# A two-part load of image 0's modes, ring loads held at two seams, and a reordered last image in a Fourier layer kernel

## The chip, the cores and the metric

The kernel runs on one core of a Trainium2 chip. The metric is the device time of one execution in microseconds (us). The program is unrolled for TensorE (PE), ScalarE (ACT), VectorE (DVE) and GpSimd (POOL); SyncE (SP) issues most of the transfers.

## What is computed

The input x has shape 8 x 256 x 256 x 64 (image, row, column, channel), in fp32, and out = x + layer(groupnorm(x)):

```python
def _L0_conv_ref(x, w0, w1, res_w, res_b):
    res = jnp.einsum('nhwi,io->nhwo', x, res_w) + res_b
    x_ft = jnp.fft.rfft2(jnp.transpose(x, (0, 3, 1, 2)), s=(r, r), norm='ortho')
    blk0 = x_ft[:, :, :m, :m]                       # m = 32
    blk1 = x_ft[:, :, r - m:, :m]
    out0 = jnp.einsum('nixy,xyio->noxy', blk0, W0)  # complex, 64 x 64 channels for each mode
    out1 = jnp.einsum('nixy,xyio->noxy', blk1, W1)
    ...
    y = jnp.fft.irfft2(out_ft, s=(r, r), norm='ortho')
    return jax.nn.silu(jnp.transpose(y, (0, 2, 3, 1)) + res)
```

The group norm has 32 groups of two channels. 64 x 32 modes are kept, and their weights are 64 MiB.

## The kernel before, in words

**Forward.** x is read once for the statistics and the forward transform. It comes in chunks of 1 MiB, each in two transfers, into a ring of eight slots (`ring`, L227). PE transforms along a row (L670), transposes (L686), and transforms along the columns (L699, 32 row pairs of the trace for each of 16 `q`); two sums over partitions for the variance (L654) stand between the `q` of an image. ACT copies PSUM out (L375, L382, L395), and DVE takes statistics (L491) and a chain of small steps that ends in the scale of an image (L518 to L537).

**The first seam.** After the last image's chunks the same ring takes the weights: `load_weights` fills slots 0 to 7 (L259) as their x is used up. PE works meanwhile on the last image's transposes and columns. Then the last scale, the last copies into `spectrum`, and the mixing begins.

**Mixing.** 64 steps, one for each row frequency (L747: 64 matmuls and 64 weight loads in the trace, on one slot). DVE combines the spectrum, and DVE, ACT and POOL each copy blocks. After every second step ACT copies a bank out (L420) and stores it to the DRAM tensor `mixed` (L424), at the rows of its frequencies.

**The second seam.** SP fills the eight slots with x again, now in units of 1 MiB (`load_unit`, L277): slots 0 and 1 after their last mixing step, slot 2 after the modes of image 0 are loaded, the others behind it. POOL loads the modes of image 0 once everything is stored (`load_modes`, L335, two transfers of 512 KiB), adds a correction to mode 0 (L341), copies them into another order (L346), scales the small weights of the residual path (L353) and loads the modes of image 1. PE makes all rows of image 0 from its modes: 16 calls of `along_h_back` (L761, 32 matmuls of the trace each) in eight banks. ACT copies each out (L452).

**Backward.** Eight images of 16 rounds; a round handles one unit of x. In a round PE does: the residual product (`residual`, L774; its four parts with `a == 0` wait for the SiLU of the unit before, since that frees their bank), the first half of the transposes of the unit before (`turn_back`, L797), the row transform (`along_w_back`, L786), the second half of those transposes, and, but for the last image, one `along_h_back` for the next image (L761). ACT applies SiLU (L445, two instructions of a round) and copies rows (L452); DVE transposes x for the next round (L613) and adds the transposed result to x in the slot (L619, four pieces of a unit). SP stores the unit (L282) when its last piece is added, waits for the store of two units before, and loads the unit eight ahead into that slot.

The order of the work on each engine is the order of the code; no planner moves it. The lines around the changed calls:

```python
for s in range(USLOTS):
    sp.wait_ge(mix_done, 4 + KH - 8 + s + 1)
    if s == 2:
        sp.wait_ge(modes_loaded, 32)
    load_unit(s, s)
store_unit(0, 0)
store_unit(1, 1)
```

## Time and profile before

| what | us |
|---|---|
| median of 3 runs (1431.04 to 1432.64) | 1431.26 |
| the profiled execution: its own time | 1431.54 |
| the profiled execution: span | 1429.7 |
| forward transforms, to the first mixing step | 0 to 431.8 |
| mixing | 431.8 to 634.9 |
| second seam, to the first row transform of image 0 | 634.9 to 676.2 |
| backward, images 0 to 6 | 676.2 to 1330.5 |
| backward, image 7, and the end | 1330.5 to 1429.7 |

The stages are read from the timeline of PE: the first and last instruction of each line. The span starts with the first instruction of the program. PE is busy 89% of it, DVE 77%, ACT 41%, POOL 8%. Matmul ends are modelled, so the starts of matmuls are what to compare.

### The profile page before, as it was taken

The page shows a single profiled execution, that of the slowest core. Times are in us where ns is not written, and L with a number is a line of the kernel's source. Part 1 is how long each engine was busy: PE and PEld are TensorE (multiplying, and loading weights), DVE is VectorE, ACT ScalarE, POOL GpSimd, SP SyncE. Part 2 cuts the span into 40 slices and gives each one's busy share as a digit, 9 for nine tenths or more (in the row PEclk, how much of TensorE's full clock was granted, in tenths as well). Part 3 has the DMA queues.
Part 4 walks back from the last instruction along what each step waited for, and adds up shares of the span by engine and source line. Part 5 has one row for each costly group of instructions (what it writes and reads, how often), then busy time and mean ns, then how long its engine had stood idle before and what let it go on. Part 6 is the DMA issues. An engine that isn't in the chain of part 4 may idle for free.

```text
span 1429.7 us, 56817 instructions
## 1 busy us (share of the span) xinstructions
PE 1269.0 (89%) x25666; PEld 845.3 (59%) x25666; DVE 1100.2 (77%) x2148; ACT 590.3 (41%) x844; POOL 114.9 (8%) x124
## 2 busy tenths in 40 slices
PE   4799889989977666756999999999999999999997
PEld 1344444444457666745666666666666666666654
DVE  5899999999856545430788888888878888888886
ACT  1334442443355444423444444444444444444332
POOL 0000000000013222214001001000010010000000
PEclk9999999999998999997999999999999999999999
DMA  9999999999988999977599999999999999999996
GB/s 323 349 349 347 349 346 343 348 347 345 343 254 279 361 364 367 365 242 241 208 361 354 397 367 371 383 345 400 364 364 376 361 379 371 361 364 360 366 373 249
DMA packets 349880, 491.02 MB, mean 343 GB/s; under 512 B 11562, under 2 KB 216394, under 8 KB 349642
## 3 DMA queue, kind: packets, MB, share of 16 engines
q1 hardware_dynamic: 338442, 470.62, 95.6%
q0 software_dynamic: 2496, 8.40, 2.5%
q10 hardware_dynamic: 8704, 8.39, 1.7%
q8 instruction: 202, 3.31, 0.9%
q14 instruction: 36, 0.29, 0.1%
HBM read 344.76 MB, written 142.61 MB: 341 GB/s over the span
## 4 chain that ended last, share of the span: by engine, by line
PE 63%; issue 5%; DMA 1%; ACT 0%; POOL 0%; DVE 0%; DVEq 0%; ACTq 0%; POOLq 0%
PE psum L774 18%; PE psum L786 16%; PE psum L797 10%; PE psum L747 10%; PE psum L761 9%; DMA work<-mixed_modes 0%; POOL work L346 0%; DVE ring L619 0%; DMA mixed_modes<-work 0%; ACT work L431 0%; ACT work L420 0%; ACT work L445 0%; ACT L445 0%; ACT work L430 0%; POOL work L335 0%
## 5 line engine op out<-in xcount | busy, mean ns | idle before, releaser
L619 DVE TENSOR_TENSOR ring<-psum,ring 128x512 f32<-128x512 f32 x512 | 329.2, 685 | 140.8 <-PE psum L797 135.3
L445 ACT ACTIVATE work<-psum 128x1024 f32<-128x1024 f32 x256 | 248.4, 1021 | 390.6 <-PE psum L786 390.5
L491 DVE BATCH_NORM_STATS2 cells<-ring 128x6 f32<-128x256 f32 x1024 | 339.0, 416 | 23.4 <-DMA ring<-x 23.3
L613 DVE STREAM_TRANSPOSE work<-ring 128x2048 f32<-128x2048 f32 x128 | 294.5, 2301 | 44.2 <-PE psum L774 44.2
L670 PE MATMUL psum<-ring,const 64*64 64x512 f32 x2048 | 240.1, 606 | 37.4 <-DMA ring<-x 26.3
L774 PE MATMUL psum<-work,w_cur 32*64 32x512 f32 x4096 | 266.5, 600 | 1.8 <-issue 1.1
L786 PE MATMUL psum<-const,spectrum 64*128 64x256 f32 x2048 | 249.1, 383 | 0.0
L797 PEld LDWEIGHTS psum<-const,work 64*128 64x128 f32 x4096 | 157.5, 139 | 117.2 <-issue 102.7
L786 PEld LDWEIGHTS psum<-const,spectrum 64*128 64x128 f32 x2048 | 185.7, 188 | 20.4 <-issue 0.8
L747 PE MATMUL psum<-ring,work 128*64 128x64 f32 x4096 | 139.3, 232 | 64.3 <-issue 61.2
L797 PE MATMUL psum<-const,work 64*128 64x64 f32 x4096 | 175.1, 225 | 1.5 <-DVE ring L619 1.5
L747 PEld LDWEIGHTS psum<-ring,work 128*64 128x64 f32 x4096 | 135.1, 147 | 68.6 <-issue 68.6
L670 PEld LDWEIGHTS psum<-ring,const 64*64 64x64 f32 x2048 | 79.5, 135 | 155.7 <-issue 124.5
L375 ACT COPY work<-psum 128x512 f32<-128x512 f32 x128 | 69.7, 590 | 219.3 <-PE psum L670 219.3
L761 PE MATMUL psum<-const,work 128*32 128x128 f32 x4096 | 140.7, 281 | 19.6 <-POOL work L346 14.6
L774 PEld LDWEIGHTS psum<-work,w_cur 32*64 32x64 f32 x4096 | 79.4, 131 | 100.7 <-issue 89.5
L761 PEld LDWEIGHTS psum<-const,work 128*32 128x32 f32 x4096 | 109.7, 112 | 28.2 <-issue 20.7
L452 ACT COPY spectrum<-psum 128x512 f32<-128x512 f32 x128 | 74.9, 585 | 67.2 <-PE psum L761 67.1
L593 DVE TENSOR_SCALAR work<-work 32x512 f32<-32x512 f32 x64 | 26.7, 418 | 92.4 <-PE psum L747 92.2
L699 PEld LDWEIGHTS psum<-const,work 128*32 128x32 f32 x4096 | 64.2, 112 | 53.8 <-issue 52.1
L699 PE MATMUL psum<-const,work 128*32 128x65 f32 x4096 | 76.2, 225 | 6.7 <-issue 5.4
L430 ACT COPY work<-work 32x512 f32<-32x512 f32 x64 | 39.5, 618 | 100.3 <-PE psum L747 86.4
(63 smaller groups left out, 530.4 us busy)
## 6 DMA issues: line engine op xcount, KB each, us to landing
ring<-x SPq DMA_DIRECT2D x256, 512.0 KB, 8.7
ring<-x SPq DMA_DIRECT2D x128, 1024.0 KB, 9.9
out<-ring SPq DMA_DIRECT2D x128, 1024.0 KB, 7.1
ring<-w SPq DMA_DIRECT2D x128, 512.0 KB, 8.3
mixed_modes<-work ACTq DMA_DIRECT2D x32, 256.0 KB
work<-mixed_modes POOLq DMA_DIRECT2D x16, 512.0 KB, 10.1
const<-table SPq DMA_DIRECT2D x1, 722.0 KB, 4.3
spare<-table SPq DMA_DIRECT2D x4, 0.0 KB
```

The source lines that it names most:

```text
L445: nc.scalar.activation(tail_cell[u % 2][:, :, i:i + 3:2, :].rearrange("p m r q -> p r m q"), psum[:, 2 * i:2 * i + 2, :].rearrange("p r (m ...
L452: nc.scalar.copy(rows_back[cur][:, :, PIECE * u:PIECE * (u + 1)], psum[:, bank, :].rearrange("p (o h) -> p h o", o=PIECE)).then_inc(ih_cop ...
L491: ins = nc.vector.bn_stats(cells[:, n % 2, two, g:g + 2, :].rearrange("p e k -> p (e k)"), rows[:, :, 2 * g:2 * g + 4].rearrange("p h (e c ...
L613: nc.vector.transpose(xt[u % 2], x_flat[u % USLOTS]).then_inc(xt_ready, 1)
L619: ins = nc.vector.tensor_tensor(row, psum[:, bank, :], row, ALU.add)
L670: ins = nc.tensor.matmul(psum[C * g:C * (g + 1), r, :], fw[rows, j, :], duo_slot[(2 * two + g) % XSLOTS][rows, :, C * j:C * (j + 1)], star ...
L699: ins = nc.tensor.matmul(psum[32 * f:32 * (f + 1), 4 + q // 4, at:at + WAVES], rows_h[:, m, q % 2::2], gh[:, half, ri, :], start=(half, ri ...
L747: ins = nc.tensor.matmul(psum[C * g:C * (g + 1), s // 2, (4 * (s % 2) + t) * C:(4 * (s % 2) + t + 1) * C], blocks[:, s % 4, 2 * q + e, v, ...
L761: ins = nc.tensor.matmul(psum[at:at + 32, bank, i * P:(i + 1) * P], of[:, PIECE * u + i, :], eh[:, ri, half * P:(half + 1) * P], start=Tru ...
L774: ins = nc.tensor.matmul(psum[C * g:C * (g + 1), i, :], w_cur[32 * r:32 * (r + 1), cur, a, :], xt_cell[u % 2][32 * r:32 * (r + 1), :, g, : ...
L786: ins = nc.tensor.matmul(psum[:, PAIRS.index(r), 256 * sub:256 * (sub + 1)], rows_back[cur][half, h:h + 2, :], ew[half, :], start=False, s ...
L797: ins = nc.tensor.transpose(psum[:, banks[g], m * C:(m + 1) * C], tail[u % 2][rows, cols:cols + P], ident[rows, rows])
```

## The change

It has four parts. (1) SP waits for the last column transform (`fh_done`) before it loads weights into slots 6 and 7. (2) Image 0's modes come in two parts: the mixing steps' results are stored in the order of the steps (the table of `eh` is permuted to match), SP loads the rows of the first seven rounds of mixing before it loads x, and ACT loads the last eight rows of each part (8 partitions x 8 KiB) after its last store. PE reads these modes in place, 64 elements apart, without POOL's copy; the residual of unit 0 and the correction come earlier, and four banks instead of eight are used. POOL loads the modes of image 1 right after the last store. (3) x units 4 to 6 are loaded when 8, 12 and 16 calls of `along_h_back` are done, unit 7 after 20, that is, after that of round 3 of image 0. (4) In the last image PE does the first half of the transposes behind the row transform, and the last unit is stored in four parts.

```diff
+    kh = kh.reshape(2, KH // 8, 4).transpose(1, 0, 2).reshape(-1)
...
+        first_modes = work[:, 1, 3 * KW * C:4 * KW * C].rearrange("p (k o) -> p k o", o=C)
...
                 sp.wait_ge(fw_done, CHUNKS * N - XSLOTS + s + 2)
+                if s == XSLOTS - 2:
+                    sp.wait_ge(fh_done, 4 * N)
                 load_weights(s, 0)
                 load_weights(s + 1, 0)
...
+            for m in range(4):
+                sp.wait_ge(mixed_stored[m], 16 * 8)
+            for ri in range(2):
+                sp.dma_start(first_modes[ri * KH:ri * KH + KH - 8].rearrange("p (g t) o -> p g (t o)", t=4),
+                             mixed_out[0, ri, 0:KH - 8]).then_inc(early_loaded, 16)
             for s in range(USLOTS):
                 sp.wait_ge(mix_done, 4 + KH - 8 + s + 1)
                 if s == 2:
-                    sp.wait_ge(modes_loaded, 32)
+                    sp.wait_ge(late_loaded, 32)
+                elif s >= 4:
+                    sp.wait_ge(ih_done, 4 * (s - 2))
                 load_unit(s, s)
...
+            last = N * ROUNDS - 1
+            for b in range(BAND):
+                if b < BAND - 1:
+                    sp.wait_ge(added_part, (BAND - 1) * last + b + 1)
                 else:
-                    store_unit((u + 2) % USLOTS, ROUNDS * (N - 1) + u + 2)
+                    sp.wait_ge(added, last + 1)
+                sp.dma_start(out_units[:, BAND * last + b:BAND * last + b + 1, :], x_unit[USLOTS - 1][:, b:b + 1, :]
+                             ).then_inc(last_stored, 16)
...
+            pool.wait_ge(pool_blocks, KH)
+            scale_weights(0)
...
+            pool.wait_ge(early_loaded, 32)
+            nc.gpsimd.tensor_tensor(first_modes[0:1, 0:1, :], first_modes[0:1, 0:1, :], correction[:, 0:1, :],
+                                    ALU.add).then_inc(modes_summed, 1)
             for m in range(4):
                 pool.wait_ge(mixed_stored[m], 16 * 9)
-            load_modes(0)
-            pool.wait_ge(correction_ready, 1)
-            for n in range(N):
+            load_modes(1)
+            for n in range(1, N):
...
-                kh = 4 * it + 2 * m if m < 2 else 4 * it + MODE + 2 * (m - 2)
-                act.dma_start(mixed_in[:, ds(kh, 2), :], mix_out[:, m, :, :]).then_inc(mixed_stored[m], 16)
+                kh = 8 * it + 2 * m
+                act.dma_start(mixed_in[:, kh:kh + 2, :], mix_out[:, m, :, :]).then_inc(mixed_stored[m], 16)
...
+            for m in range(4):
+                act.wait_ge(mixed_stored[m], 16 * 9)
+            for ri in range(2):
+                act.dma_start(first_modes[(ri + 1) * KH - 8:(ri + 1) * KH].rearrange("p (g t) o -> p g (t o)", t=4),
+                              mixed_out[0, ri, KH - 8:KH]).then_inc(late_loaded, 16)
...
+                    if not (late or first and u == 0):
+                        first_half()
                     if u == 0:
                         pe.wait_ge(ih_copied, ROUNDS * (n + 1))
                     along_w_back(n, u, cur)
+                    if late and not (first and u == 0):
+                        first_half()
...
+            residual(0, 0, 0, free=False)
+            pe.wait_ge(early_loaded, 32)
+            pe.wait_ge(late_loaded, 32)
+            pe.wait_ge(modes_summed, 1)
             pe.wait_ge(correction_ready, 1)
-            pe.wait_ge(modes_ready, 1)
             for u in range(ROUNDS):
-                if u >= 8:
-                    pe.wait_ge(ih_copied, u - 7)
-                along_h_back(u, u % 8, modes[0])
+                if u >= 4:
+                    pe.wait_ge(ih_copied, u - 3)
+                along_h_back(u, 4 + u % 4, lambda o: first_modes[:, :, o])
```

PE at the second seam, before, from the last mixing step (L747) through `along_h_back` (L761) to the residual (L774) and row transform (L786) of unit 0:

```order
L747 MATMUL psum<-ring,work 64x64 [waits pool_blocks,w_loaded7,act_blocks,dve_blocks]
L747 MATMUL psum<-ring,work 64x64 x31
L761 MATMUL psum<-const,work 32x128 [waits modes_ready,correction_ready,mix_banks]
L761 MATMUL psum<-const,work 32x128 x127
L761 MATMUL psum<-const,work 32x128 [waits ih_copied]
```

The same place in the changed program (L786 is mixing, L813 the residual, L800 `along_h_back`):

```order
L786 MATMUL psum<-ring,work 64x64 [waits pool_blocks,w_loaded7,act_blocks,dve_blocks]
L786 MATMUL psum<-ring,work 64x64 x31
L813 MATMUL psum<-work,w_cur 64x512 [waits xt_ready,weights_ready,mix_banks]
L813 MATMUL psum<-work,w_cur 64x512 x15
L800 MATMUL psum<-const,work 32x128 [waits modes_summed,correction_ready,late_loaded,early_loaded]
```

The residual has moved ahead of the wait for the modes, and that wait is now for two loads instead of POOL's copy. SP at the second seam in the changed program (L294 is the first part of the modes, L284 an x unit, L289 a store); before, the eight loads stood there without the first two rows and without `ih_done`:

```order
L294 DMA work<-mixed_modes 56x8x256 [waits mixed_stored2,mixed_stored3,mixed_stored1,mixed_stored0]
L294 DMA work<-mixed_modes 56x8x256
L284 DMA ring<-x 128x4x512 [waits mix_done] x2
L284 DMA ring<-x 128x4x512 [waits late_loaded,mix_done]
L284 DMA ring<-x 128x4x512 [waits mix_done]
L284 DMA ring<-x 128x4x512 [waits ih_done,mix_done] x4
L289 DMA out<-ring 128x4x512 [waits added] x3
```

The first three stores now stand behind a load that waits for round 3. PE in a round of the last image in the changed program (L813 residual, L825 row transform, L836 transposes); before, the pair of rows with `added_part,silu_done` stood ahead of the row transform:

```order
L813 MATMUL psum<-work,w_cur 64x512 x9
L825 MATMUL psum<-const,spectrum 128x256 x8
L836 MATMUL psum<-const,work 128x64 [waits added_part,silu_done]
L836 MATMUL psum<-const,work 128x64 x15
L836 MATMUL psum<-const,work 128x64 [waits added]
```

The row transform follows the residual directly, and both halves of the transposes lie between it and the next residual.

## Rows read from the trace of the kernel before

**Rows 1.** Windows by stage: us of each engine (instructions), clock, DMA share, GB/s
```profile
649.50:674.20 24.70, 19.10 (x512) 18.44 (x512) 0.00 (x0) 9.37 (x16) 8.33 (x10) 0.78 1.01 307
...
1330.50:1414.60 84.10, 84.10 (x1206) 50.51 (x1202) 69.45 (x74) 28.90 (x31) 0.00 (x0) 1.00 0.96 349
```

**Rows 2.** Timeline of one round of the last image: start us, us, engine, line
```profile
1376.26 2.30 DVE L613 STREAM_TRANSPOSE work<-ring 128x2048 f32<-128x2048 f32 x1
...
1377.69 0.71 PE L797 MATMUL psum<-const,work 64*128 64x64 f32 x16
...
1378.24 1.95 PE L786 MATMUL psum<-const,spectrum 64*128 64x256 f32 x16
...
1379.48 1.94 ACT L445 ACTIVATE work<-psum 128x1024 f32<-128x1024 f32 x2 [3.72 <-PE psum L786]
...
1380.65 2.77 PE L774 MATMUL psum<-work,w_cur 32*64 32x512 f32 x32
```

**Rows 3.** Timeline, the last rounds of image 6 and the last image's second residual
```profile
1323.69 1.08 PE L761 MATMUL psum<-const,work 128*32 128x128 f32 x32
...
1324.70 1.97 PE L774 MATMUL psum<-work,w_cur 32*64 32x512 f32 x32
...
1326.61 0.71 PE L797 MATMUL psum<-const,work 64*128 64x64 f32 x16
...
1335.40 1.09 PE L774 MATMUL psum<-work,w_cur 32*64 32x512 f32 x8
```

**Rows 4.** Window of a stretch of image 1, columns as in rows 1
```profile
784.00:810.00 26.00, 26.00 (x524) 17.83 (x527) 21.07 (x23) 12.16 (x15) 0.00 (x0) 1.00 1.05 403
```

**Rows 5.** DMA issues, 1330 to 1400: KB, median us to landing
```profile
ring<-x SPq DMA_DIRECT2D x12, 1024.0 KB, 9.3
```

**Rows 6.** Timeline of the end: last residual, last adds
```profile
1414.59 2.77 PE L774 MATMUL psum<-work,w_cur 32*64 32x512 f32 x32
...
1422.46 2.48 DVE L619 TENSOR_TENSOR ring<-psum,ring 128x512 f32<-128x512 f32 x4 [0.87 <-PE psum L797]
```

**Rows 7.** DMA issues, 1400 to 1430
```profile
out<-ring SPq DMA_DIRECT2D x5, 1024.0 KB, 4.3
```

**Rows 8.** Timeline, POOL at the second seam
```profile
638.26 1.39 POOL L335 DMA_DIRECT2D work<-mixed_modes  x2 [11.80 <-DMA mixed_modes<-work]
...
645.75 3.62 POOL L346 COPY work<-work 128x2048 f32<-128x2048 f32 x1
```

**Rows 9.** Timeline of PE, end of mixing to the first residual
```profile
610.30 3.96 PE L747 MATMUL psum<-ring,work 128*64 128x64 f32 x127 [2.48 <-issue]
...
628.80 6.11 PE L747 MATMUL psum<-ring,work 128*64 128x64 f32 x196 [1.57 <-issue]
649.51 7.16 PE L761 MATMUL psum<-const,work 128*32 128x128 f32 x184 [14.61 <-POOL work L346]
657.67 3.70 PE L761 MATMUL psum<-const,work 128*32 128x128 f32 x128 [1.00 <-issue]
665.25 8.24 PE L761 MATMUL psum<-const,work 128*32 128x128 f32 x200 [3.88 <-issue]
674.24 1.98 PE L774 MATMUL psum<-work,w_cur 32*64 32x512 f32 x32 [0.75 <-issue]
```

**Rows 10.** Windows within mixing and at its end, columns as in rows 1
```profile
601.00:614.00 13.00, 7.99 (x266) 7.71 (x263) 6.64 (x22) 6.41 (x12) 3.51 (x4) 1.00 1.09 372
628.80:634.90 6.10, 6.10 (x196) 5.95 (x196) 3.34 (x2) 0.59 (x1) 0.00 (x0) 1.00 0.20 65
```

**Rows 11.** DMA over the whole span: a queue, and issues with us to landing
```profile
q8 instruction: 202, 3.31, 0.9%
...
scale_quad<-scales POOLq DMA_DIRECT2D x4, 2.0 KB, 2.1
```

**Rows 12.** Timeline, PE at the first seam
```profile
419.07 0.43 PE L699 MATMUL psum<-const,work 128*32 128x65 f32 x5 [3.33 <-issue]
```

**Rows 13.** Page, costliest groups: weight loads of `along_h_back`
```profile
L761 PEld LDWEIGHTS psum<-const,work 128*32 128x32 f32 x4096 | 109.7, 112 | 28.2 <-issue 20.7
```

55 lines of the change are left out of this document (34 added, 21 removed).

## The prediction

> **What bounds the kernel now.** I first cut the span into stages by PE's timeline, then read the windows of each stage, then the rows of one round. In images 0 to 6 PE runs almost without a gap: 676.2 to 1330.5 for 112 rounds, 5.84 us each, and nothing of the change touches these rounds, so I leave them as they are. Three other places have slack.
>
> The last image: its rounds take 5.66 us, (1414.59 - 1380.65) / 6 [rows 2, 6], though the 1.01 us of `along_h_back` is gone from them [rows 3]. PE counts as busy for all of the stage's 84.10 us [rows 1], but the residual L774 lasts 2.77 us where 1.97 is usual [rows 2, 3]: it waits inside for the SiLU. The cycle is row transform, SiLU (starts 1.24 us after it, two in 1.94), second part of the residual; the first half of the transposes (0.55 us) lies in this cycle too.
>
> The second seam: mixing ends at 634.91, the last store is through at 638.2, POOL's load, correction and copy last to 649.4, and only then does PE start on image 0's rows [rows 8, 9]. That stage takes 24.7 us for 512 matmuls [rows 1], in three bursts with gaps of 1.00 and 3.88 us whose cause the trace calls "issue", and at a mean clock of 0.78 [rows 1, 9].
>
> What "issue" is: bursts of PE in mixing are 126 to 128 matmuls with their weight loads, so about 256 instructions, then a gap of 2.5 us; a burst and its gap make 6.4 us. DMA share is 1.09 there. In 628.80 to 634.9, with DMA at 0.20, 196 pairs run in one piece [rows 9, 10]. A queue named instruction moved 3.31 MB in 202 packets, 16.4 KB each [rows 11]. I read this as code loaded in blocks of 256 instructions, late when DMA is full. At the first seam the same gap stands 5 matmuls before the sum (L654) that the last variance needs: 3.33 us [rows 12].
>
> The Trainium skill ("Runtime: NRT & Kernel Launch", Instruction fetch mechanics) says the same of the blocks, but calls the cost of crossing one "mostly hidden". The gaps of 2.5 and 3.9 us in these rows speak against that. By the page, holding transfers would give nothing at either seam, and the sum would be that of rival (a) below, about 6 us higher.
>
> **The sum, against the profiled execution's 1431.54** (its span of 1429.7 plus 1.84 around it; the median of the runs is 0.28 lower).
>
> First seam. Without slots 6 and 7 (2 MiB, some 5 us) DMA is drained earlier, and the block that PE waits 3.33 us for comes sooner. Best case: the gap goes, -3.3. Worst: the block is loaded amid the x transfers anyway, and the held 2 MiB then falls on the first mixing blocks and makes one of them late, +2.5 as in rows 9. I take **-1.0**. Before the slots are read there are six steps of at least 2 us, so the weights themselves are not late.
>
> End of mixing. Storing at other rows costs nothing: same size, same packets. Behind the last weights now come 0.9 MB of modes and then x units 0 and 1, so DMA is full some 3 to 4 us longer, into the stretch from 628.80 in which PE had no gap. Between 0 and 2.5 (one gap); I take **+1.3**. DVE's correction moved into step 16 is two small instructions on an engine that is ahead there: 0.
>
> Start of image 0's rows. After the last store is through (638.2) ACT issues two loads of 64 KB (0.4 us each) and PE waits for both. Landing: 2.1 us for small transfers [rows 11], at most 7.5, which is POOL's pair of 512 KiB up to its copy [rows 8], since POOL's loads for image 1 run beside. I take 2.2, nearest in size to the small one: start at 638.2 + 0.8 + 2.2 = 641.2 instead of 649.51, **-8.3**. The copy L346 (3.62) goes from the path; early modes, correction and `scale_weights(0)` are over before.
>
> The rows themselves. At the pace of the middle burst (3.70 us for 128) the 512 pairs need 14.8 us [rows 9]. PE now idles about 3.7 us before them instead of 14.6, with the residual in between, so I expect the full clock. Three block borders lie inside. With idle DMA they cost nothing (14.8); with the longest gap of before each, 3.88, the stage is 26.4. In that time DMA still has image 1's modes, x units 2 and 3, image 2's modes (POOL loads them as soon as it has copied image 1's), and one by one units 4, 5, 6: mostly full. So I take gaps of 1.7 each, 20.0 in all, against 24.7: **-4.7**. Four banks are enough: ACT's 16 copies are busy 9.37 us, 0.6 each [rows 1], against 0.9 for a bank on PE. The residual of unit 0 is done before: **-1.9** (1324.70 to 1326.61) [rows 3].
>
> Held units. Unit 7 goes out after round 3, and stores 0, 1, 2 stand behind it: 4 MiB at once. A full DMA moves 403 GB/s [rows 4], 2.6 us for 1 MiB. Load 8 waits for store 0, two stores are still ahead of it, so it lands about 5 x 2.6 + 1.7 = 14.7 us (1.7 is what a store takes beyond its 2.6 [rows 7]) after unit 7 was issued. It is needed at the start of round 7, 3 x 5.84 = 17.5 us after. Later ones gain 5.84 - 5.2 = 0.6 us a round. No stall: **0**, with less than 3 us to spare.
>
> The last image. PE's own work in a round: residual 1.91, first half 0.55, row transform and second half 2.41 [rows 2, 3], together 4.87. In the new order the SiLU has both halves of the transposes as cover: it ends 1.24 + 1.94 = 3.18 after the row transform starts; the residual starts at 2.96 and needs the second SiLU only 0.5 later. DVE needs 2.30 + 2.48 = 4.8 [rows 2, 6], so it follows just in time. 14 rounds at 4.87 instead of 5.66: -11.1. In the last round the row transform starts 1.91 instead of 3.25 after the residual: -1.3. But then both adds come after it, so the last transposes start later (+1.2), and the four small stores queue behind the store of unit 14, which is issued later: the end comes 0.6 later, counted from that row transform. A store of 1 MiB lands in 4.3 us [rows 7]; the end is bound by two of them in a row. DMA: a load and a store at 403 GB/s take 5.2 us a round, more than 4.87, for 12 rounds: 4 us; loads land in 9.3 us [rows 5] and may take 3 x 4.87 - 0.8 = 13.8, so 4.5 are free: +0.3. Together **-11.5**.
>
> Sum: -1.0 + 1.3 - 8.3 - 4.7 - 1.9 - 11.5 = -26.1: 1405.4, and 1405 as a median.
>
> **The rivals.**
> (a) Blocks of code are as late as ever, since DMA is still full: the stage of the rows stays at 24.7 us and the first seam gives nothing. For it: the list of transfers above. Against it: each hold takes 1 MiB or 2 out. 1405.4 + 4.7 + 1.0 = 1411.
> (b) The last image becomes bound by DMA: 5.2 us a round for the 11 rounds with loads, +3.6: 1409. For it: share 1.05 at 403 GB/s; against it: the depth of the ring.
> (c) Reading modes 64 elements apart slows PE's weight loads. The trace shows no such read on PE; POOL's copy, which has it, takes 1.8 ns an element [rows 8]. If a load of 32 columns takes as long as that, 57 ns, a pair takes 57 instead of 29: 29 us for the stage, +9: 1415. If loads no longer overlap matmuls, each pair costs the 112 ns of a weight load [rows 13] on top: 512 x 112 = 57 us more, 1462, **slower than before**. The point that decides: the stage must pass 20.0 + 26.1 = 46.1 us, 90 ns a pair. Against: both kinds of reads are one element at a time anyway, and 112 ns are mostly latency that overlaps.
> The Trainium skill ("SBUF — State Buffer", Door 1) has a line of 16 bytes and a penalty for each new line, "So how far you can stride for free depends on dtype: 4 fp32". By it the modes are read at a penalty, 64 elements apart; it gives the direction of (c), and no row here shows its size.
> (d) Held units starve the ring: if DMA moved only the 349 GB/s of the last image [rows 1], 3.0 us for 1 MiB, load 8 would land at 16.7 of 17.5, and image 2's modes or any gap would stop DVE. +3: 1408.
> (e) At the second seam nothing is gained because the late load takes as long as POOL's (7.5): start at 646.5, +5.3, 1411. (That it does less than it says there.)
>
> **How the numbers follow.** Forecast 0.55; (a) 0.15, (b) 0.08, (c) 0.05 for 1415 and 0.04 for slower, (d) 0.06, (e) 0.07. A measurement here tells 0.2%, 2.9 us. Only the last of (c) is not faster, and 0.01 for none: faster 0.95, same 0.01, slower 0.04. Low end: rows in 15 us, first seam -3.3: 1398, and 1397 with a mixing end at no cost. High end: (a) and (b) partly together, or (c)'s first: 1414.
>
> **What would show it.** In the profile after: the first `along_h_back` 6 us after mixing ends (before 14.6); its stage 20 us in four bursts, DMA share there about 1 at first; the clock at its higher level throughout; residuals of the last image at 1.97 us and rounds of 4.9; no wait of DVE for x in rounds 6 to 9 of image 0 nor in the last image; one store in four at the end. Wrong if PE's weight loads at L761 have grown, if the last image's rounds are 5.2 or more, or if mixing ends over 3 us later.

## The result and the profile after

| | before | changed |
|---|---|---|
| median | 1431.04 us (5 runs, 1428.83 to 1432.64) | 1420.97 us (5 runs, 1414.96 to 1422.16) |
| span of the profiled execution | 1429.7 | 1419.2 |
| ratio | | 0.9917, 95% interval 0.99 to 0.9934 |

The change makes the kernel 0.8% faster, 10 us, where 26 us had been forecast; 1420.97 lies above the range of 1397 to 1414. Lines in the changed kernel: L786 is mixing, L813 the residual, L800 `along_h_back`, L825 the row transform, L836 the transposes, L479 SiLU, L468 ACT's late loads, L358 POOL's loads of modes, L284 an x unit, L264 weights, L326 the last stores.

Where the 10.5 us of span came from, stage by stage; the third column is a second profile of the same changed kernel (a control run, told below):

| stage (bounded by starts of PE's instructions) | before | changed | control | forecast |
|---|---|---|---|---|
| end of mixing, from the span's start | 634.91 | 635.49 | 634.94 | +0.3 |
| to the first `along_h_back` | 14.60 | 12.27 | 12.28 | -8.3 |
| to the first row transform of image 0 (before with the residual inside) | 26.64 | 19.17 | 19.43 | -6.6 |
| to the first residual of the last image | 654.39 | 658.77 | 655.75 | 0 |
| to the end of the span | 99.16 | 93.5 | 92.7 | -11.5 |

The first seam, timeline of PE: start us, us, engine, line, then in brackets the idle time before it and what ended it.

```profile
414.91 0.31 PE L738 MATMUL psum<-const,work 128*32 128x65 f32 x5 [0.72 <-issue]
...
418.64 2.02 PE L738 MATMUL psum<-const,work 128*32 128x65 f32 x128 [1.00 <-issue]
422.11 1.68 PE L738 MATMUL psum<-const,work 128*32 128x65 f32 x103 [1.45 <-issue]
...
427.63 3.72 PE L786 MATMUL psum<-ring,work 128*64 128x64 f32 x119 [0.56 <-ACT work L460]
```

The gap of 3.33 us [rows 12] is 0.72 now, but two later ones of 1.00 and 1.45 have come. Mixing starts at 427.63, before at 431.80. Of these 4.2 us, 1.5 stand ahead of the seam already: the column transforms in front of the gap begin at 411.26, before at 412.80. No run shows why.

The second seam, timeline of PE, ACT's queue and POOL:

```profile
613.41 3.95 PE L786 MATMUL psum<-ring,work 128*64 128x64 f32 x126 [1.14 <-POOL work L350]
...
619.66 5.63 PE L786 MATMUL psum<-ring,work 128*64 128x64 f32 x126 [2.31 <-issue]
...
627.21 4.07 PE L786 MATMUL psum<-ring,work 128*64 128x64 f32 x126 [1.92 <-issue]
...
633.16 2.33 PE L786 MATMUL psum<-ring,work 128*64 128x64 f32 x70 [1.88 <-issue]
...
636.17 1.98 PE L813 MATMUL psum<-work,w_cur 32*64 32x512 f32 x32 [0.68 <-ACT work L449]
...
638.37 1.96 ACTq L468 DMA_DIRECT2D work<-mixed_modes  x2
638.85 1.44 POOL L358 DMA_DIRECT2D work<-mixed_modes  x2 [12.59 <-DMA mixed_modes<-work]
...
647.76 14.17 PE L800 MATMUL psum<-const,work 128*32 128x128 f32 x407 [9.62 <-issue]
...
662.50 3.65 PE L800 MATMUL psum<-const,work 128*32 128x128 f32 x105 [0.57 <-issue]
```

From 619.66 PE needs 5.63 us for 126 matmuls, where 3.95 is usual: its clock was at 1.2 GHz (0.51) in 620.2 to 623.7, after the gap of 2.31. And gaps of 1.92 and 1.88 stand in a stretch that had none after 628.80 before [rows 9]: the lead of 4.2 us from the first seam is gone when mixing ends. The last weights landed at 619.0, before at 622.4, so 3.4 us of it were still there then: it is lost in the last eight steps. The row of 647.76 shows the first `along_h_back`: 9.4 us after ACT issued the first late load. Then its 512 matmuls run with one gap of 0.57 us.

The clock and the transfers there, windows (us of each engine, clock, DMA share, GB/s):

```profile
640.70:651.00 10.30, 3.24 (x63) 3.27 (x67) 0.00 (x0) 0.59 (x1) 3.38 (x2) 0.50 0.68 157
651.00:667.00 16.00, 14.65 (x461) 14.31 (x451) 7.44 (x1) 8.80 (x15) 8.58 (x7) 1.00 0.92 283
```

The clock was at its lower level, 1.2 GHz, from 640.7 to 651.0, after PE's pause between the residual and the late loads, and at 2.4 GHz behind.

DMA queues in 640.6 to 643.4, and then in 643.5 to 647.6 (packets, MB, share); q0 carries POOL's modes of image 1, q10 ACT's loads:

```profile
q0 software_dynamic: 149, 0.55, 102.4%
```

```profile
q0 software_dynamic: 117, 0.41, 51.6%
q10 hardware_dynamic: 71, 0.06, 9.8%
```

The first late load's packets ran at 639.9, 1.55 us after its issue. The second was issued 1.29 us after the first, at 639.66, but none of its packets moves before 643.5, while POOL's queue moves 149.

The last image, timeline of one round:

```profile
1376.94 2.30 PE L813 MATMUL psum<-work,w_cur 32*64 32x512 f32 x32
...
1379.17 2.00 PE L825 MATMUL psum<-const,spectrum 64*128 64x256 f32 x16
...
1380.46 1.94 ACT L479 ACTIVATE work<-psum 128x1024 f32<-128x1024 f32 x2 [3.22 <-PE psum L825]
...
1381.00 1.16 PE L836 MATMUL psum<-const,work 64*128 64x64 f32 x32
...
1382.09 2.30 PE L813 MATMUL psum<-work,w_cur 32*64 32x512 f32 x32
...
1384.33 2.00 PE L825 MATMUL psum<-const,spectrum 64*128 64x256 f32 x16
```

A round is 5.16 us (1384.33 - 1379.17), and all 15 steps from row transform to row transform are the same within 0.01, before 5.66 [rows 2, 6]. The residual lasts 2.30 us where its own work is 1.97 [rows 3]: it still waits inside for a SiLU. The end:

```profile
1404.95 2.00 PE L825 MATMUL psum<-const,spectrum 64*128 64x256 f32 x16
...
1410.82 2.48 DVE L658 TENSOR_TENSOR ring<-psum,ring 128x512 f32<-128x512 f32 x4 [0.87 <-PE psum L836]
1411.54 3.24 SPq L326 DMA_DIRECT2D out<-ring  x4
```

From the last row transform to the end of the span 14.2 us pass, before 11.9.

### The profile page after: what moved, and what is told of

Read it like the earlier page. It is cut to its first block, busy times and chain, and to the rows that moved or that the text cites. A ratio compares the mean times of both kernels' runs of the same rounds, so it can differ in the third digit from the quotient of the medians.

```text
span 1419.2 us, 56831 instructions
## 1 busy us (share of the span) xinstructions
PE 1264.8 (89%) x25666; PEld 846.7 (60%) x25666; DVE 1105.5 (78%) x2148; ACT 590.4 (42%) x844; POOL 114.4 (8%) x121
## 3 DMA queue, kind: packets, MB, share of 16 engines
q0 software_dynamic: 2208, 7.35, 2.3%
q8 instruction: 203, 3.33, 0.9%
## 4 chain that ended last, share of the span: by engine, by line
PE 63%; issue 6%; DVE 0%; ACT 0%; POOL 0%; DVEq 0%; ACTq 0%; POOLq 0%
PE psum L813 18%; PE psum L825 16%; PE psum L836 10%; PE psum L786 10%; PE psum L800 9%; DVE ring L658 0%; ACT work L479 0%; POOL work L350 0%; ACT L479 0%; ACT work L460 0%; DVEq L107 0%; ACT spectrum L486 0%; ACT work L449 0%; DVE spectrum L597 0%; ACT work L459 0%
## 5 line engine op out<-in xcount | busy, mean ns | idle before, releaser
L479 ACT ACTIVATE work<-psum 128x1024 f32<-128x1024 f32 x256 | 248.4, 1023 | 385.2 <-PE psum L825 385.1
L652 DVE STREAM_TRANSPOSE work<-ring 128x2048 f32<-128x2048 f32 x128 | 299.8, 2342 | 25.9 <-DMA ring<-x 25.9
L813 PE MATMUL psum<-work,w_cur 32*64 32x512 f32 x4096 | 261.3, 600 | 2.2 <-issue 0.8
L825 PE MATMUL psum<-const,spectrum 64*128 64x256 f32 x2048 | 250.3, 384 | 0.8 <-ACT spectrum L486 0.8
L836 PEld LDWEIGHTS psum<-const,work 64*128 64x128 f32 x4096 | 156.8, 139 | 106.0 <-issue 93.3
L825 PEld LDWEIGHTS psum<-const,spectrum 64*128 64x128 f32 x2048 | 186.4, 188 | 33.1 <-issue 14.0
L786 PE MATMUL psum<-ring,work 128*64 128x64 f32 x4096 | 142.3, 234 | 66.1 <-issue 64.4
L786 PEld LDWEIGHTS psum<-ring,work 128*64 128x64 f32 x4096 | 137.9, 149 | 70.6 <-issue 69.3
L836 PE MATMUL psum<-const,work 64*128 64x64 f32 x4096 | 172.3, 225 | 2.9 <-DVE ring L658 2.2
L800 PE MATMUL psum<-const,work 128*32 128x128 f32 x4096 | 139.9, 279 | 10.7 <-issue 10.7
L813 PEld LDWEIGHTS psum<-work,w_cur 32*64 32x64 f32 x4096 | 81.3, 131 | 92.9 <-issue 87.6
L800 PEld LDWEIGHTS psum<-const,work 128*32 128x32 f32 x4096 | 108.9, 121 | 20.2 <-issue 12.6
L738 PEld LDWEIGHTS psum<-const,work 128*32 128x32 f32 x4096 | 61.9, 109 | 53.5 <-issue 51.9
```

Source lines behind the costliest of these rows:

```text
L479: nc.scalar.activation(tail_cell[u % 2][:, :, i:i + 3:2, :].rearrange("p m r q -> p r m q"), psum[:, 2 * i:2 * i + 2, :].rearrange("p r (m ...
L652: nc.vector.transpose(xt[u % 2], x_flat[u % USLOTS]).then_inc(xt_ready, 1)
L738: ins = nc.tensor.matmul(psum[32 * f:32 * (f + 1), 4 + q // 4, at:at + WAVES], rows_h[:, m, q % 2::2], gh[:, half, ri, :], start=(half, ri ...
L786: ins = nc.tensor.matmul(psum[C * g:C * (g + 1), s // 2, (4 * (s % 2) + t) * C:(4 * (s % 2) + t + 1) * C], blocks[:, s % 4, 2 * q + e, v, ...
L800: ins = nc.tensor.matmul(psum[at:at + 32, bank, i * P:(i + 1) * P], of(PIECE * u + i), eh[:, ri, half * P:(half + 1) * P], start=True, sto ...
L813: ins = nc.tensor.matmul(psum[C * g:C * (g + 1), i, :], w_cur[32 * r:32 * (r + 1), cur, a, :], xt_cell[u % 2][32 * r:32 * (r + 1), :, g, : ...
```

## The experiments

Each is the changed kernel with one edit, unless it says otherwise; nothing else differs. Ratios are to the kernel before, on the same chip. An edit shifts the line numbers behind it by a few: L801 or L797 is `along_h_back` too.

**POOL's load behind the late loads** (its own queue out of the way).

```diff
                 pool.wait_ge(mixed_stored[m], 16 * 9)
+            pool.wait_ge(late_loaded, 32)
             load_modes(1)
```

> POOL waits for the late loads before it loads the modes of image 1. In the changed kernel the first along_h_back starts 12.3 us after mixing ends, and ACT's second late load has no packets for 2.9 us while POOL's queue moves 1.05 MB. If POOL's load is what holds it up, the late loads are through by about 642.5, the first along_h_back starts some 7 us after mixing ends, and the whole is 5 us faster than the changed kernel (about 1416 against 1421). If the late load is slow by itself (the x units or its own descriptors), the start stays at 12 us and the time at 1421. If PE's code, not the data, holds it, the start moves but the stage of the rows grows by as much.

Measured: 1415.89 us, ratio 0.9882 (0.9862 to 0.9902). Timeline of PE, SP's queue and POOL:

```profile
642.65 24.14 SPq L284 DMA_DIRECT2D ring<-x  x5
642.67 10.76 PE L801 MATMUL psum<-const,work 128*32 128x128 f32 x279 [4.70 <-issue]
643.16 1.44 POOL L358 DMA_DIRECT2D work<-mixed_modes  x2 [16.97 <-DMA work<-mixed_modes]
...
657.23 9.08 PE L801 MATMUL psum<-const,work 128*32 128x128 f32 x233 [3.80 <-issue]
```

The first `along_h_back` starts 7.35 us after mixing ends instead of 12.27: POOL's load was what held the late one up. But now x units 2 and 3 and the modes of image 1 are issued in one moment (642.65 to 643.9) and a gap of 3.80 us stands inside the rows; their stage is 24.4 us, and the row transform starts at 667.11, no earlier than in the changed kernel (666.93). So the start of the rows is confirmed, and so is the third case of the expectation, as far as the gap goes. The profiled execution is the slowest of the four (1419.36; the others 1415.5 to 1416.2), so it does not show where the median, 5 us below the changed kernel's, comes from. The intervals of the two ratios overlap: a gain for the whole kernel is likely, and not shown.

**The last unit in one store.**

```diff
-            for b in range(BAND):
...
-                sp.dma_start(out_units[:, BAND * last + b:BAND * last + b + 1, :], x_unit[USLOTS - 1][:, b:b + 1, :]
-                             ).then_inc(last_stored, 16)
...
+            sp.wait_ge(added, last + 1)
+            sp.dma_start(out_units[:, BAND * last:BAND * last + BAND, :], x_unit[USLOTS - 1]).then_inc(last_stored, 16)
```

> The last unit is stored in one piece of 1 MiB after its last add, instead of in four. In the changed kernel the tail from the last row transform is 14.25 us, before it was 11.86. If the four stores cost their own issues and landings (3.2 us each, behind each other), the tail shrinks by 1 to 2.4 us. If the tail is set by the later adds and by the store of unit 14 ahead, it stays within 0.5 us of 14.25, or grows by up to 1.5, since nothing of the last unit is moved before its last add.

Measured: 1421.12 us, ratio 0.9918 (0.9897 to 0.9939), the changed kernel's. From the last row transform to the last landing 12.7 us, against 13.8 in the changed kernel; but six other profiles with the four stores have 13.0 (four of them), 13.6 and 13.7, and two more with the one store 13.1 and 13.4. Four stores or one make no difference that these runs can tell.

**Without the hold of slots 6 and 7.**

```diff
-                if s == XSLOTS - 2:
-                    sp.wait_ge(fh_done, 4 * N)
```

> The weights of slots 6 and 7 are loaded at once again, all else as changed. If the hold is what took the gap of 3.33 us at the first seam away, that gap comes back, mixing starts at about 431.8 instead of 427.6, and the end of mixing moves by less than that, to about 636 to 638, because the bursts inside catch up. If the start came from elsewhere (where code blocks fall in the changed program), mixing still starts at 427.6.

Measured: 1421.73 us, ratio 0.9919 (0.9895 to 0.9942). Timeline of PE:

```profile
417.53 0.31 PE L736 MATMUL psum<-const,work 128*32 128x65 f32 x5 [2.34 <-issue]
...
430.52 1.70 PE L784 MATMUL psum<-ring,work 128*64 128x64 f32 x50 [0.56 <-ACT work L458]
```

The gap is back with 2.34 us and mixing starts at 430.52: the hold is worth 2.9 us there. Mixing ends at 636.93, 1.4 later than with the hold, and the whole is no slower that could be measured. Of these 2.9 us of lead, 1.4 are left when mixing ends.

**x units 4 to 7 not held.**

```diff
-                elif s >= 4:
-                    sp.wait_ge(ih_done, 4 * (s - 2))
```

> x units 4 to 7 are loaded as soon as mixing and the late loads allow, not after along_h_back calls. If the hold gives the rows stage its 7.5 us and costs images 0 to 6 their 4.4 us, the rows stage goes back to about 25 us with gaps of 1 to 4 us, images 0 to 6 go from 658.8 to about 654.5, and the sum stays at 1421 within 2 us. If the stage is short because of fewer other transfers and the copy is gone, it stays at 19 to 20 us. If images 0 to 6 are longer because of where code blocks fall in the changed program, they stay at 658 to 659 us.

Measured: 1424.13 us, ratio 0.9937 (0.992 to 0.9953). Timeline of PE in the stage of the rows:

```profile
647.94 10.77 PE L798 MATMUL psum<-const,work 128*32 128x128 f32 x279 [9.78 <-issue]
660.30 4.41 PE L798 MATMUL psum<-const,work 128*32 128x128 f32 x128 [1.60 <-issue]
668.16 4.95 PE L798 MATMUL psum<-const,work 128*32 128x128 f32 x105 [3.44 <-issue]
673.91 2.00 PE L823 MATMUL psum<-const,spectrum 64*128 64x256 f32 x16 [0.80 <-ACT spectrum L484]
```

The stage is 25.97 us, with gaps of 1.60 and 3.44. With the hold it was 19.2, 22.4, 22.6, 22.0, 20.3, 19.4 and 19.7 in seven profiles that share the place. So the hold gives this stage its gain, 3.4 to 6.8 us by this one profile without it. For the whole kernel it is worth less: 1424.13 against 1421.12 and 1421.73 in the two experiments above, and its interval overlaps with theirs. The other half of the expectation falls: images 0 to 6 don't become shorter without the hold. From the first row transform of image 0 to that of image 7 it is 659.3 us without the hold, 660.7 and 657.7 in the two profiles with it, and 656.5 to 661.2 in all twelve profiles that hold units; before it was 656.8.

This trace also shows what ends such a gap. DMA in 665.7 to 666.9, the queue named instruction (packets, MB, share):

```profile
q8 instruction: 1, 0.02, 5.8%
```

It is one packet of 16 KB, from 665.72 to 666.83, and the first since the one that ended at 658.77. PE goes on 1.33 us behind it, at 668.16, and 1.53 us behind the one before, at 660.30. In the mixing of the kernel before (430 to 634 us) all 29 gaps of 0.4 us or more that are put down to "issue" end 1.26 to 1.63 us after such a packet, of 32 that move in that time; in the changed kernel all 30 do, 1.24 to 1.58 us after. So these gaps are waits for code, which the prediction had inferred from the length of the bursts and the name of the queue.

**The last image's old order.**

```diff
-                    late = not ahead
+                    late = False
```

> The last image's transposes are back ahead of the row transform, all else as changed. If the new order gives what the profile of the changed kernel shows, rounds of the last image go from 5.16 back to 5.66 us (14 of them, 7.0), the row transform of the last round starts some 1.3 us later after its residual, the tail behind it shrinks from about 13.4 to 11.5 or 12, and the sum is 6 us slower than the changed kernel, 1427. If the gain comes from elsewhere (fewer transfers in the ring), the rounds stay at 5.2.

Measured: 1423.69 us, ratio 0.9951 (0.9937 to 0.9964). Its rounds are 5.657 us again, exactly those of before, and the first row transform of the last image to the last one takes 84.86 us, before 84.85, changed 77.35. The new order gives 7.5 us there, less some of it in the tail; by the ratios it is worth 5 to 6 us.

**x unit 1 behind the late loads.**

```diff
-                if s == 2:
+                if s == 1:
                     sp.wait_ge(late_loaded, 32)
```

> x unit 1 too is loaded after the late loads, so that only the early modes and unit 0 follow the last weights. If the transfers behind the last weights make the code blocks of the last 8 mixing steps late, mixing takes 1.5 to 2.5 us less than in the changed kernel (207.3 to 208.2 in four profiles, before 203.1); the units behind are later but not missed. If the early modes alone do it, mixing stays within 0.5 us. The start of image 0's rows then follows mixing's end by 12.3 us as in the changed kernel, or by less, 9 to 10, if unit 1 was one of the transfers ahead of the late loads.

Measured: 1421.9 us, ratio 0.9935 (0.9923 to 0.9948). Mixing takes 207.68 us, as in the changed kernel (207.86), so unit 1 isn't what costs there. The late loads are no earlier either (12.34). Three units are now issued together behind them, and the stage of the rows is 26.5 us. The expected 1.5 to 2.5 us did not come. What else lies behind the last weights are the early modes.

**SiLU on half of the columns in the last image.**

```diff
-                    nc.scalar.activation(tail_cell[u % 2][:, :, i:i + 3:2, :].rearrange("p m r q -> p r m q"),
-                                         psum[:, 2 * i:2 * i + 2, :].rearrange("p r (m q) -> p r m q", q=32),
+                    w = WIDE if n == N - 1 else 2 * WIDE
+                    nc.scalar.activation(tail_cell[u % 2][:, 0:w, i:i + 3:2, :].rearrange("p m r q -> p r m q"),
+                                         psum[:, 2 * i:2 * i + 2, 0:32 * w].rearrange("p r (m q) -> p r m q", q=32),
```

> In the last image SiLU works on half of the columns (the other half of its output is left out). Each of its two instructions then takes about 0.55 us instead of 0.97. If the round of 5.16 us is row transform, two SiLUs, residual (1.29 + 1.94 + 1.93 = 5.16), a round becomes as long as PE's own work, 4.87 us, since 1.29 + 1.1 + 1.93 = 4.3 is less. If DMA or DVE's adds set the 5.16, it stays.

Measured: 1415.87 us (2 runs); the kernel leaves out SiLU's output for the other half of the columns. Timeline of two rounds of the last image (PEld are weight loads):

```profile
1376.79 2.00 PE L826 MATMUL psum<-const,spectrum 64*128 64x256 f32 x16
...
1378.92 0.60 ACT L480 ACTIVATE work<-psum 128x512 f32<-128x512 f32 x1 [0.24 <-PE psum L826]
...
1379.71 0.23 PEld L814 LDWEIGHTS psum<-work,w_cur 32*64 32x64 f32 x16
1379.71 1.97 PE L814 MATMUL psum<-work,w_cur 32*64 32x512 f32 x32
...
1381.61 2.00 PE L826 MATMUL psum<-const,spectrum 64*128 64x256 f32 x16
```

A round is 4.82 us (1381.61 - 1376.79) and the residual 1.97: with a SiLU that is over in time, PE's own work sets the round. The 1 MiB of load and 1 MiB of store a round are the same, so neither DMA nor DVE's transpose and adds (2.30 + 2.48) set the 5.16.

Here all 16 weight loads of the residual's parts with `a == 0` run in its first 0.23 us, those behind the second SiLU too. In the changed kernel, in the round shown above, only eight do, and the others follow when the second SiLU is over, at 1382.40:

```profile
1382.09 0.21 PEld L813 LDWEIGHTS psum<-work,w_cur 32*64 32x64 f32 x8
1382.45 0.28 PEld L813 LDWEIGHTS psum<-work,w_cur 32*64 32x64 f32 x12 [0.15 <-ACT work L479]
```

**Half of the products in mixing.**

```diff
-                        for e in range(2):
+                        for e in range(1):
...
-                                        start=(e, v) == (0, 0), stop=(e, v) == (1, 1))
+                                        start=(e, v) == (0, 0), stop=(e, v) == (0, 1))
```

> Mixing does only half of its products (the sum over the second half of each group is left out): 32 matmuls and 32 weight loads a step instead of 64, with the same transfers. If a step of mixing is bound by code (a block of 256 instructions each 6.4 us), mixing becomes much shorter, until its 1 MiB of weights a step bounds it: at 403 GB/s 2.6 us, 166 us in all with less code to load. If it is bound by the transfers, it stays at 200 us or more. At the end of mixing half as many block borders lie amid the early modes and x, so the last 8 steps take less than in proportion if code is what is late there.

Measured: 1412.16 us (2 runs); the kernel leaves out the sum over the second half of each group. What PE waited for in 440 to 600: us in total, times, longest us.

```profile
PE psum L786 <- DMA ring<-w: 47.6, 37, 2.3
```

And the same view of the changed kernel:

```profile
PE psum L786 <- issue: 50.6, 24, 3.2
```

Mixing shrinks only from 207.9 to 193.3 us for half the matmuls. The DMA share in this stretch is 1.09 in both kernels, at 365 GB/s and 364; half as much PE work only turns 50.6 us of "issue" into 47.6 us of waiting for weights. So the middle of mixing is paced by the transfers, weights and code together. The last eight steps are not, since their weights are in the ring: from the last landing of weights to the end of mixing it is 12.5 us before (622.4 to 634.9) and 16.5 in the changed kernel (619.0 to 635.5). With half the products PE is not behind when the last weights land, and mixing ends 2.1 us later.

**The changed kernel again, as a control.**

> The changed kernel once more, as a yardstick on this chip: 1421 us within 3, and a second profile of the same code. Mixing takes 207 to 208.5, its end to the first along_h_back 12.2 to 12.4, the last image's rounds 5.157. The stage of image 0's rows, 19.2 in the first profile, 22.4, 22.6, 22.0 and 20.3 in four experiments that leave it alone, shows how far it varies from run to run.

Measured: 1417.61 us, ratio 0.9909 (0.9895 to 0.9922), span 1415.1. Every stage is within 0.8 us of the first profile but for images 0 to 6, which are 3.0 us shorter. Runs of this kernel differ by up to 7 us, and in these two profiles most of the difference lies there.

**Early modes behind x units 0 and 1.** SP's two loads of the first part of the modes move from ahead of unit 0 to ahead of unit 2.

```diff
-            for m in range(4):
-                sp.wait_ge(mixed_stored[m], 16 * 8)
-            for ri in range(2):
-                sp.dma_start(first_modes[ri * KH:ri * KH + KH - 8].rearrange("p (g t) o -> p g (t o)", t=4),
-                             mixed_out[0, ri, 0:KH - 8]).then_inc(early_loaded, 16)
...
+                if s == 2:
+                    for m in range(4):
+                        sp.wait_ge(mixed_stored[m], 16 * 8)
+                    for ri in range(2):
+                        sp.dma_start(first_modes[ri * KH:ri * KH + KH - 8].rearrange("p (g t) o -> p g (t o)", t=4),
+                                     mixed_out[0, ri, 0:KH - 8]).then_inc(early_loaded, 16)
```

> The loads of the first part of image 0's modes (0.9 MB) stand behind x units 0 and 1 and after mixing step 58, all else as changed. Before, the last 8 mixing steps took 12.3 us from the landing of the last weights, in the changed kernel 16.3, and holding unit 1 gave 15.6, so it is not that. If the 0.9 MB ahead of unit 0 make the last code blocks late, mixing now takes 204 to 205.5 instead of 207 to 208.5 and everything behind is 2 to 3 us earlier (1418). If the cost comes from where the block borders fall now, mixing stays at 207 to 208.5. The early modes then land near 632 and are not missed, since the late ones land later.

Measured: 1413.54 us, ratio 0.9871 (0.9856 to 0.9886), 4.1 us below the control on the same chip. The end of mixing, timeline of PE:

```profile
615.65 3.95 PE L787 MATMUL psum<-ring,work 128*64 128x64 f32 x126 [1.25 <-POOL work L351]
622.18 11.65 PE L787 MATMUL psum<-ring,work 128*64 128x64 f32 x322 [2.58 <-issue]
```

The last 322 matmuls run in one piece of 11.65 us, as at the end before, and from the last landing of weights to the end of mixing it is 13.3 us (620.5 to 633.8), in the control 16.2 (618.7 to 634.9). Mixing takes 205.1 us against 207.4. In the nine profiles with the early modes ahead of unit 0 and all of mixing the stretch from the last weights on is 15.1 to 16.9 us (15.6 with unit 1 held); in the three with them behind, the two below included, 12.8 to 13.3. The clock isn't the difference: its mean in 619 to 634 is 0.89 in this run and in the control alike. So the 0.9 MB ahead of unit 0 cost 2 to 3 us in this stretch. All of mixing takes 205.1, 206.5 and 205.4 us in these three, and 207.3 to 208.9 in the eight others that hold slots 6 and 7. The spans of the two profiled executions are only 1.5 us apart (1413.6 and 1415.1), so how the 4.1 us of the medians divide is not shown.

**Three edits together.** The diffs of POOL's load, of the one store and of the early modes, as above, in one kernel.

> Three edits together: POOL behind the late loads, early modes behind units 0 and 1, the last unit in one store. If they add up: 5 us at the start of image 0's rows (of which the first experiment kept 0 in its profile and 5 in its median), 2.5 at the end of mixing, 0.7 at the end: 1413 to 1416. If the stage of the rows takes back what the start gives (24.4 us in the first experiment's profile, with units 2 and 3 and the modes of image 1 issued in one moment), 1417 to 1419.

Measured: 1417.34 us, ratio 0.9899 (0.9884 to 0.9914): the control's time, and slower than the early modes alone. Timeline of PE in the stage of the rows:

```profile
641.70 10.34 PE L797 MATMUL psum<-const,work 128*32 128x128 f32 x279 [4.68 <-issue]
655.98 8.54 PE L797 MATMUL psum<-const,work 128*32 128x128 f32 x233 [3.94 <-issue]
```

The rows start 7.3 us after mixing again, and a gap of 3.94 us stands in them again (stage 23.6 us). The edits don't add up.

**The three edits, and x units 2 to 7 held one by one.**

```diff
-                elif s >= 4:
-                    sp.wait_ge(ih_done, 4 * (s - 2))
+                if s >= 2:
+                    sp.wait_ge(ih_done, (4, 8, 11, 14, 16, 18)[s - 2])
```

> As the three edits together, and x units 2 to 7 each behind a call of along_h_back (4, 8, 11, 14, 16, 18), so that the modes of image 1 have the transfers to themselves at first. If units 2 and 3 beside these modes make a code block late inside the stage of the rows (a gap of 3.8 us in the first experiment), the stage is 16 to 20 us, against 22 to 25 without the hold, and the time 3 to 4 us less than with the three edits alone. If the modes of image 1 alone keep the block late, the stage stays at 22 to 25. A unit that comes too late shows as a gap in PE's rounds 2 to 7 of image 0.

Measured: **1408.36 us** (1407.49 to 1408.82), ratio 0.9836 (0.9823 to 0.985), 9.0 us below the three edits alone and 9.3 below the control. Timeline of PE:

```profile
640.40 17.54 PE L797 MATMUL psum<-const,work 128*32 128x128 f32 x512 [4.70 <-issue]
658.75 2.00 PE L822 MATMUL psum<-const,spectrum 64*128 64x256 f32 x16 [0.82 <-ACT spectrum L483]
```

Only 3 to 4 us had been expected. Start and stage are both kept: 7.4 us from mixing to the first `along_h_back`, and all 512 matmuls in one piece of 17.5 us. The windows of its two parts:

```profile
640.40:650.00 9.60, 9.60 (x270) 9.60 (x274) 0.00 (x0) 4.15 (x8) 3.10 (x4) 0.84 0.77 190
650.00:658.70 8.70, 7.94 (x252) 7.71 (x245) 6.82 (x1) 5.24 (x9) 8.70 (x1) 1.00 0.97 302
```

The DMA share is 0.77 at 190 GB/s in the first part, where the three edits alone have 0.87 at 254 (641.7 to 652.0), and no code block is late. Rounds 1 to 8 of image 0 have no gap: no unit came too late. This version beats both kernels. Of the 8.8 us between the spans of the two profiles (1415.4 and 1406.6) the stage of the rows has 5.3; another 1.3 lie ahead of the end of mixing, which the edit does not touch, and 2.7 in images 0 to 6, so not all of the 9.0 is shown to be the hold's. The queue of ACT in it, from just after the second late load's issue until PE starts:

```profile
q10 hardware_dynamic: 144, 0.13, 14.2%
```

All 144 packets of both loads lie in this window, the second load's 1.4 us behind its issue.

## Why the prediction was wrong, and where it was right

The sign was right, the size was not: -26.1 forecast, -10.5 in the first profile and -14.6 in the control. By its own terms:

**First seam and end of mixing** (-1.0 and +1.3). Their sum was right by luck, 0.3 against 0.6 and 0.0: each was too small, and they cancelled. The start of mixing came 4.2 us earlier, beyond the low bound of -3.3; 2.9 of it are the hold's (the run without it), inside the bounds, and the rest had come ahead of the seam. Mixing then took 4.3 to 4.8 longer, beyond the bound of 2.5. The cause was put down rightly to what follows the last weights, but to modes and units alike; the run with unit 1 held and the run with the early modes moved show that the early modes cost it, 2 to 3 us. The working had also left out that the transfers pace mixing (half the products, nearly the same time), so that a lead at its start is worth only what the last weights keep of it. They kept 3.4 of 4.2 us (landing at 619.0, before at 622.4), and the last eight steps then took 4.0 longer, most of it by the early modes.

**Start of image 0's rows** (-8.3, measured -2.3). This step failed most, by 6.0 us. It was to be 6.3 us after mixing and was 12.3. Both its parts were mis-sized. With POOL out of the way it is 7.35: two issues 1.29 us apart and a landing 3.2 after the second (640.40 - 637.22), instead of 0.4 apart and 2.2. The other 5 us is a wait that the text had named in the bound and in rival (e), but not taken: the small load ended about when POOL's did (the start at 647.76, POOL's second landing at 647.49). The choice of the value went by size (64 KB is nearest to the small transfer); what decided is who issues beside it: POOL's two loads came 0.5 and 1.2 us after ACT's first and before or beside its second, and the second then got nothing for 2.4 us longer than alone. The Trainium skill ("DMA: Bandwidth & Descriptors", Queues, rings and completion order) says that each engine goes round the queues that have work, a packet at a time. That would give ACT's queue a turn among POOL's from 641.1 on; in 640.6 to 643.4 the trace shows none. The rule is at odds with these rows, unless the load's work had not reached the queue by then, which no run here tells apart.

**The rows** (-4.7 and -1.9 for the residual, measured -7.5 and -7.2). Right in direction, and 0.6 to 0.9 more than forecast; in four other profiles with this stage untouched it was 1.1 to 3.4 us longer. The reason holds: gaps in the rows come from code blocks that are late while units and modes are loaded, 26.0 us without the hold and 18.4 with all units held, and each gap ends behind a packet of code (the run without the hold of units). Two details were wrong. There was one gap of 0.6 and not three of 1.7; and the clock was not at its higher level throughout, but at 1.2 GHz until 651.0, behind a pause of 9.6 us and not 3.7. A shorter pause did not keep it either: in the last experiment, behind 4.70 us, it was at 1.2 GHz from 640.0 to 643.4 and at 2.4 GHz from then on. Rival (c) falls by its price, not by its mechanism. Weight loads of `along_h_back` in the changed kernel, first of image 0's modes (read in place, 64 elements apart) at 2.4 GHz, then of copied modes in the rounds (busy us, mean ns):

```profile
L800 PEld LDWEIGHTS psum<-const,work 128*32 128x32 f32 x330 | 10.4, 199 | 0.0
```

```profile
L800 PEld LDWEIGHTS psum<-const,work 128*32 128x32 f32 x336 | 8.6, 109 | 0.7
```

A strided load takes 199 ns, one of copied modes 109 (before 112 [rows 13]). But it overlaps: 330 of them pass in 10.0 us, 30.3 ns a pair, where 28.9 was the pace before [rows 9]. That is 0.7 us in 512 pairs, not 9 or 57. The Trainium skill ("SBUF — State Buffer", Door 1) has a penalty for each new line of 16 bytes; the 90 ns agree with its direction, and the path doesn't feel them.

**Images 0 to 6** (0, measured +4.4 and +1.4). No stall of DVE for x came, as forecast. What the rounds lose are gaps for code blocks, at rounds 17, 46, 48, 64, 80 and 81, next to loads of modes; all rounds but some ten have 5.83 us, in every kernel. Round 17 has 6.1 to 7.1 us in all 13 profiles of the changed kernel and its variants, and 5.85 before. Timeline of PE in it, and the packets of the queue named instruction in 767.6 to 768.9, in the changed kernel:

```profile
770.36 0.28 PE L836 MATMUL psum<-const,work 64*128 64x64 f32 x2 [0.79 <-issue]
```

```profile
q8 instruction: 1, 0.02, 6.0%
```

The packet ends at 768.91 and PE goes on 1.45 us behind it; a gap in each of rounds 46, 48, 64, 80 and 81 ends 1.25 to 1.51 us behind one. So they are waits for code. Why round 17 has one now is not shown; that the borders of the blocks have moved in the program would explain it, and it is about 1 us of the difference. The rest changes from run to run: three variants of the changed kernel have 656.5 to 656.6 us, less than the 656.8 before. The hold of the units is not shown to cost anything here.

**The last image** (-11.5, measured -5.7 and -6.5). The order does what was said, and gives 14 x 0.50 = 7.0 instead of 11.1. The step that failed: "the residual starts at 2.96 and needs the second SiLU only 0.5 later". The residual needs it at its start: its weight loads behind the second SiLU run in the first 0.23 us where nothing holds them (the run with half the SiLU), beside those behind the first. SiLU ends 3.23 us after the row transform's start (1382.40 in the round shown), and 1.93 us of residual still follow; their sum is the round of 5.16. The rows of before had it too: there SiLU ends at 1381.42 [rows 2] and the next round's transposes start at 1383.35 (1377.69 + 5.66), the same 1.93 behind it. With half the SiLU the round was 4.82, close to the 4.87 that the text had worked out for PE's own work. Rival (b), DMA as the bound at 5.2, gave the right number for a wrong reason: the same bytes went through at 4.82. From the last row transform to the last landing the tail is 13.0 to 13.8 us, before 11.4: 1.5 to 2.3 longer, where +0.6 was forecast.

**Rivals.** (a) falls: the stage of the rows did get shorter. (b) and (c) fall as causes. (d): no starved ring. (e) is what happened at the start of the rows, and not alone: with it and the last image's real round the text's sum would have been 1405.4 + 5.3 + 4.1 = 1415, 3 us below the control and 6 below the first measurement.

The Trainium skill ("Runtime: NRT & Kernel Launch", Instruction fetch mechanics) calls crossing a block "mostly hidden". It was weighed against rows ahead of the prediction, and the runs bear the rows out: the same 512 matmuls of the rows have gaps of 5.0 us in sum with units 4 to 7 unheld, and none in the last experiment, where all are held.

## What to carry to other kernels

In an unrolled kernel code is a transfer like any other: where PE's program runs through a stretch in which DMA is full, each block of it may be late (gaps of 1 to 4 us here), so non-urgent loads are to be spaced out behind PE's progress. An edit that starts PE earlier can give it all back by bunching the loads: in two profiles image 0's rows began 5 us sooner after mixing, and its row transform still came 31.0 and 31.8 us after mixing (changed kernel 31.4 and 31.7), until the loads were spaced (25.7; the last two experiments are 9.0 us apart). Issue no large load beside a small one on which the critical path waits: here the small one took its neighbours' time (9.4 us to PE's start, 4.5 alone). Where a pipeline's round is a cycle through another engine, look which instruction of a group needs the other engine's result first; here a wait at the residual's start delayed all 1.93 us of it.

## What was not expected of the hardware

A load of 64 KB took 5 us longer when 1 MB of another queue was issued within 1.2 us of it (9.4 us from the first issue to PE's start, against 4.5). Two such loads on ACT's queue were issued 1.29 us apart, not 0.4. Weight loads that read 64 elements apart took 199 ns, those of copied modes 109, and the pace of the pairs went only from 28.9 to 30.3 ns. A gap before late code ends 1.2 to 1.7 us after the 16 KB packet has moved. Halving PE's work in a stage with a DMA share of 1.09 left its GB/s at 365 against 364, and only renamed PE's waits, from "issue" to weights. And seven profiles of the same code in the same place differed by 3.4 us in 19, most of it in the length of "issue" gaps (0.5 to 2.7 us in sum), so a single profile of such a stage is not a measurement of it.
